# Mixing stage: the transposes of the inversion's incoming rows moved between the making and the use of the carried state

## Chip, core and metric

One of the eight cores of a Trainium2 chip runs the whole program in one launch. The metric is device time in microseconds (us), the median of several executions. TensorE is PE in the profile (PEld its weight loads), VectorE is DVE, ScalarE is ACT, GpSimd is POOL, and SyncE (SP) issues nearly all the transfers.

## The reference, cut to what matters

Input is x, 64 blocks of 128 rows by 256 columns, in fp32. Two layers follow each other; each adds the result of an attention over the 128 rows of a block and then that of a feed-forward part. The feed-forward part of layer 0 is a gated delta rule over sequences of 512 rows with 8 heads of 64, once for each of 4 experts of which a row chooses 2:

```
S = S * exp(g_t)
delta = (v_t - k_t S) * beta_t
S = S + k_t^T delta
o_t = (q_t * scale) S
core = o (weighted over the chosen experts), normed, gated, times Wo
```

A chunked form computes it: inside 128 rows the step by step rule becomes a triangular system of equations. Its 32 x 32 diagonal blocks are inverted ahead of time, and the rest is matrix products and a solve in four block steps. A state of 64 x 64 per head is carried from one chunk to the next.

## The kernel before, in words

Three phases run one after the other: `phase_rows` (layer 0's attention and the projections of the delta rule, with results in scratch memory), `phase_mix` (the delta rule: the mixing stage), and `phase_experts` (layer 1). Only `phase_mix` is touched.

`phase_mix` handles one of the 64 blocks per turn. The chosen rows of a block make two chunks, t = 0 and t = 1, of 128 rows each; chunk 1 starts from the state that chunk 0 leaves. Each engine has its own `turn(it, ...)`, an order written out by hand. Semaphore counts (`Count`, with `at(turn, k)` the value to wait for) tie the engines together; `hold(engine)` is a no-op of its own behind a wait.

TensorE's turn, in order: the four block steps of chunk 0 (`solve`, `pull`, `solve_rest`), with parts of the block before between them (`out_transposed`, `out_rows`, `permuted`); `carry_over`; the transposes `to_systems`; the four block steps of chunk 1, which begin with `solve(it, 1, 0, base1)`, again with other work between them (`from_systems`, `y_transposed`, `project`); and last the `products` of the block that follows.

`carry_over` has three parts:

- **state** (L1324): 32 small matmuls into PSUM banks 0 to 3, which release `state_ps`. ScalarE copies the 128 x 256 result to `c_state` (L1541) and releases `state_ready`.
- **cross** (L1332): 32 matmuls with `c_state`, which release `cross_ps`. VectorE scales the result (`c_from0`, L1785), subtracts it from the values (`c_base1`, L1789), and releases `base1_ready`.
- **ocross** (L1337): 8 matmuls with `c_state`, which release `ocross_ps`. VectorE scales them (`c_o_from0`, L1792).

The trace counts two records for each of these fp32 matmuls: 64, 64 and 16.

The inversion runs IN = 18 blocks ahead of the mixing, a quarter block (4 rows of all systems) a turn. ScalarE lays out what comes in, `b_a_now` (L1511), and releases `a_ready`; TensorE transposes it with 4 full 128 x 128 transposes into PSUM bank 6 (`to_systems`, L1345) and releases `sys_ps`; VectorE takes it from there (`enter`, L1734). Bank 6 held the products of chunk 1 until VectorE's `queries_mixed(it, 1)` (L1673) released `q_ready[1]`. So `to_systems` stands in the 46 turns in which 18 blocks lie ahead (turn 0, and a loop over turns 1 to 45: `entering`); the 18 turns after them have none. In ScalarE's order `stage_systems` (L1511) comes before the last step of chunk 0, and in VectorE's order `queries_mixed(it, 1)` does.

The end of that part of TensorE's turn, as it was:

```
carry_over(it)
pe.wait_ge(q_ready[1].sem, q_ready[1].at(it, 1))
if entering:
    to_systems(it)
pe.wait_ge(inv_in[1].sem, inv_in[1].at(it, 1))
pe.wait_ge(base1_ready.sem, base1_ready.at(it, 1))
hold(pe)
solve(it, 1, 0, base1)
```

The compiler packs waits. In the built program of the kernel before, `inv_in[1]` and `base1_ready` of an entering turn are the two conditions of one waiting instruction, between the last transpose and the first matmul of `solve`. In a turn without `to_systems` three waits stand in a row, and it makes two instructions of them: first one that waits for `base1_ready`, then one that waits for `q_ready[1]` and `inv_in[1]`. In both kinds of turn `state_ready` is a single waiting instruction ahead of cross.

Of the kernel before, what the change touches and what calls it, by code (L numbers as in the profile page):

```python
# [46 lines left out]
def quad(q):  # L47
    return slice(BK * q, BK * q + BK)


def held(q, g):


    return q ^ g
# [45 lines left out]
def hold(engine):  # L100


    engine.nop(nofuse=True)
# [806 lines left out]
def phase_mix(nc, c, dram, NB):  # L910
# [11 lines left out]
    def count(name, per, unit=1, again=False):  # L922
        counts.append(Count(ctx, nc, "c_" + name, per, unit, again))
        return counts[-1]
# [9 lines left out]
    with ctx:  # L934
# [62 lines left out]
        q_ready = [count("q%d_ready" % t, 1) for t in range(2)]  # L997
# [65 lines left out]
        def key_part(q):  # L1063
            return slice(DK * (q % 2), DK * (q % 2) + DK)

        def pair_of(q, g):
            return 2 * g + q // 2
# [7 lines left out]
        def head_cols(k, g):  # L1075
            return slice(HK * k + DK * g, HK * k + DK * g + DK)
# [34 lines left out]
        with nc.Block() as block:  # L1111
# [119 lines left out]
            def _(pe):  # L1231
# [28 lines left out]
                def pull(it, t, k):  # L1260
                    pe.wait_ge(uu_ready.sem, uu_ready.at(it, t * NB_ + k))
                    hold(pe)
                    pull_from(t, k, k - 1).then_inc(rest_ps.sem, 1)

                def solve(it, t, k, src):
                    for q in range(HQ):
                        for g in range(HG):
                            last = mm(solved[quad(held(q, g)), k, g], inv[quad(q), t, NB_ * g + k], src[quad(q), DK * g:DK * g + DK],  # L1268
                                      start=True, stop=True)
                    last.then_inc(solve_ps.sem, 1)  # L1270
# [8 lines left out]
                def out_transposed(it, t):  # L1279

                    pe.wait_ge(pcomp_in[t].sem, pcomp_in[t].at(it, 1))
                    hold(pe)
                    for k in range(NB_):
                        for q in range(HQ):
                            for g in range(HG):
                                place = quad(held(q, g))
                                last = mm(ps[key_part(q), FILL + 2 * (q // 2) + g, P * t + BK * k:P * t + P], uu[place, t, head_cols(k, g)],
                                          q_mix[place, t, g, k, 0:P - BK * k], start=k == 0, stop=True, skip_group_check=True)
                    last.then_inc(oT_ps[t].sem, 1)
# [22 lines left out]
                        last = mm(ps[:, (FILL, 1)[half], 0:D], yT[:, k], wo[:, k], start=k == 2 * half, stop=k == 2 * half + 1)  # L1312
                    last.then_inc(out_ps.sem, 1)

                def carry_over(it):

                    pe.wait_ge(krow_ready.sem, krow_ready.at(it, 1))
                    pe.wait_ge(uu_ready.sem, uu_ready.at(it, NB_))
                    hold(pe)
                    for k in range(NB_):  # L1320
                        for q in range(HQ):
                            for g in range(HG):
                                place = quad(held(q, g))
                                last = mm(ps[key_part(q), 2 * (q // 2) + g, 0:DK], krow_edge[place, head_cols(k, g)], uu[place, 0, head_cols(k, g)],  # L1324
                                          start=k == 0, stop=k == NB_ - 1)
                    last.then_inc(state_ps.sem, 1)
                    pe.wait_ge(state_ready.sem, state_ready.at(it, 1))
                    hold(pe)
                    for k in range(NB_):
                        for g in range(HG):  # L1330
                            for q in range(HQ):
                                last = mm(ps[quad(q), 0, head_cols(k, g)], kqT[key_part(q), 1, 0, pair_of(q, g), BK * k:BK * k + BK],  # L1332
                                          state[key_part(q), q // 2, g], start=True, stop=True)
                    last.then_inc(cross_ps.sem, 1)
                    for pair in range(4):
                        for odd in range(2):
                            last = mm(ps[:, 1 + FILL * odd, DK * pair:DK * pair + DK], kqT[key_part(odd), 1, 1, pair],  # L1337
                                      state[key_part(odd), pair % 2, pair // 2], start=True, stop=True)
                    last.then_inc(ocross_ps.sem, 1)

                def to_systems(it):

                    pe.wait_ge(a_ready.sem, a_ready.at(it, 1))
                    for n in range(SET):
                        last = tr(ps[:, FILL + 2, P * n:P * n + P], a_now[:, n], c["ident"][:])  # L1345
                    last.then_inc(sys_ps.sem, 1)
# [35 lines left out]
                def turn(it, before, following, entering, leaving):  # L1382
                    pe.wait_ge(vs_in[0].sem, vs_in[0].at(it, 1))
                    pe.wait_ge(inv_in[0].sem, inv_in[0].at(it, 1))
                    if before is not None:

                        pe.wait_ge(uu_ready.sem, uu_ready.at(before, 2 * NB_))
                    hold(pe)
                    solve(it, 0, 0, vs[:, 0])
                    pe.wait_ge(k_ready[0].sem, k_ready[0].at(it, 1))  # L1390
                    pull(it, 0, 1)
                    pe.wait_ge(q_ready[0].sem, q_ready[0].at(it, 1))
                    if before is not None:

                        out_transposed(before, 1)
                    solve_rest(it, 0, 1)
                    if before is not None:

                        pe.wait_ge(oT_sb[1].sem, oT_sb[1].at(before, 1))
                        out_rows(before, 0)  # L1400
                    pull(it, 0, 2)
                    products(it, 1)
                    solve_rest(it, 0, 2)
                    if before is not None:
                        out_rows(before, 1)
                    pull(it, 0, 3)
                    if before is not None:
                        pe.wait_ge(tail_in.sem, tail_in.at(before, 2))
                        permuted(before, 0)
                    solve_rest(it, 0, 3)  # L1410
                    if before is not None:
                        permuted(before, 1)
                    pe.wait_ge(kq_in[1].sem, kq_in[1].at(it, 1))
                    carry_over(it)
                    pe.wait_ge(q_ready[1].sem, q_ready[1].at(it, 1))
                    if entering:
                        to_systems(it)

                    pe.wait_ge(inv_in[1].sem, inv_in[1].at(it, 1))
                    pe.wait_ge(base1_ready.sem, base1_ready.at(it, 1))  # L1420
                    hold(pe)
                    solve(it, 1, 0, base1)
                    if leaving:
                        from_systems(it, range(0, 2))

                    pe.wait_ge(k_ready[1].sem, k_ready[1].at(it, 1))
                    pe.wait_ge(ocross_sb.sem, ocross_sb.at(it, 1))
                    pull(it, 1, 1)
                    if leaving:
                        from_systems(it, range(2, SET))  # L1430
                    solve_rest(it, 1, 1)
                    if before is not None:
                        y_transposed(before)
                    pull(it, 1, 2)
                    if before is not None:
                        project(before, 0)
                    solve_rest(it, 1, 2)
                    pull(it, 1, 3)
                    if before is not None:

                        pe.wait_ge(x2_half.sem, x2_half.at(before, 1))
                    if entering:
                        pe.wait_ge(sys_sb.sem, sys_sb.at(it + IN, 1))
                    if leaving:
                        pe.wait_ge(back_sb.sem, back_sb.at(it + OUT, 1))
                    out_transposed(it, 0)
                    solve_rest(it, 1, 3)
                    if before is not None:
                        project(before, 1)
                    if following is not None:  # L1450

                        pe.wait_ge(oT_sb[0].sem, oT_sb[0].at(it, 1))
                        products(following, 0)
# [20 lines left out]
                with pe.Fori(1, NB - IN) as it:  # L1474
                    turn(it, it - 1, it + 1, True, True)
# [1170 lines left out]
```

## Time and profile before

| | |
|---|---|
| median of 3 runs | 4736.17 us (4720.68 to 4751.21) |
| the profiled execution's own time | 4719.73 us |
| its span in the trace | 4717.8 us |
| busy in the span | PE 76%, PEld 55%, DVE 61%, ACT 35%, POOL 38% |
| granted TensorE clock, mean of the run | 0.881 |

Two views serve most. The windows table gives, for stretches of the span, each engine's busy time, then the granted clock (1.00 is 2.4 GHz, 0.50 is 1.2 GHz) and the DMA engines' share. The timeline gives instructions in order of time, merged into groups: start, duration, engine, line, operation, out<-in, shape and count; in brackets the idle time of that engine just before, and what ended it. Ends of matmuls are modelled, so a group of matmuls may seem to begin some 0.07 us before the one ahead of it ends.

### The profile page before, as it was taken

The numbers are of one execution on the slowest core, as the hardware profiler recorded it, in microseconds if no ns is written. First come the engines' busy times: TensorE is split into PE (matmuls) and PEld (weight loads), VectorE is DVE, ScalarE is ACT, GpSimd is POOL, SyncE is SP. The second block draws the span as 40 slices with busy tenths as digits, with TensorE's granted clock in tenths as the row PEclk, the third lists the DMA queues.
The fourth block names the chain that finished last, engine by engine and source line by source line (L and its number), as shares of the span: only waits on it lengthen the run. The fifth ranks groups of instructions, "written<-read, shape, count | busy, mean of one in ns | idle before, by whom it ended". The sixth has DMA issues, their size and how long they took to land. (4 is left out here: it accounts for less than half of the span.)

```text
span 4717.8 us, 186469 instructions
## 1 busy us (share of the span) xinstructions
PE 3580.1 (76%) x74096; PEld 2591.6 (55%) x74097; DVE 2888.6 (61%) x8769; ACT 1632.5 (35%) x4452; POOL 1801.0 (38%) x2082
## 2 busy tenths in 40 slices
PE   6888888888888882688888888888857767776940
PEld 4665555665555661466556565555535555555840
DVE  5655566655566655667667667573327777775533
ACT  2444334443334440223233333222215555552210
POOL 2322222332222334645545455451114444441036
PEclk8888888888888885699999999998879999997975
DMA  2333333333333333455655655545431111112654
GB/s 79 106 118 123 111 112 105 104 115 125 114 110 108 104 106 109 128 180 150 179 167 162 183 168 163 159 145 144 142 86 43 44 44 42 43 44 87 192 156 148
DMA packets 686609, 559.85 MB, mean 119 GB/s; under 512 B 231680, under 2 KB 587136, under 8 KB 686464
## 3 DMA queue, kind: packets, MB, share of 16 engines
q1 hardware_dynamic: 674176, 524.76, 36.8%
q0 software_dynamic: 12288, 33.57, 2.2%
q8 instruction: 40, 0.66, 0.1%
q14 instruction: 105, 0.86, 0.1%
HBM read 295.47 MB, written 262.67 MB: 118 GB/s over the span
## 5 line engine op out<-in xcount | busy, mean ns | idle before, releaser
L534 PE MATMUL a_ps<-a_wqkvg,a_x1nT 128*128 128x512 f32 x1024 | 545.4, 694 | 0.0
L694 POOL TENSOR_TENSOR a_rnorm<-a_ss,minus_half 128x16 f32<-128x16 f32 x64 | 185.6, 2899 | 647.4 <-DVE a_ss L859 647.4
L1489 ACT ACTIVATE c_uu<-c_ps 128x128 f32<-128x128 f32 x512 | 141.3, 276 | 795.5 <-PE c_ps L1268 795.5
L534 PEld LDWEIGHTS a_ps<-a_wqkvg,a_x1nT 128*128 128x128 f32 x1024 | 225.5, 226 | 270.1 <-issue 270.1
L1570 POOL TENSOR_TENSOR c_decay<-c_far,c_to_end 128x384 f32<-128x384 f32 (+2 forms) x192 | 149.6, 805 | 446.9 <-DVE c_q_mix L1673 383.2
L1251 PE MATMUL c_ps<-c_uu,c_k_mix 32*32 32x64 f32 x12288 | 263.5, 235 | 64.1 <-ACT c_uu L1489 45.8
L687 POOL TENSOR_TENSOR a_rstd<-a_var,minus_half 128x2 f32<-128x2 f32 x64 | 44.6, 696 | 587.8 <-DVE a_var L744 587.8
L635 ACT ACTIVATE a_tanh<-a_ps 128x512 f32<-128x512 f32 x256 | 152.2, 595 | 318.0 <-PE a_ps L534 318.0
L1251 PEld LDWEIGHTS c_ps<-c_uu,c_k_mix 32*32 32x32 f32 x12288 | 173.6, 111 | 135.0 <-issue 134.9
L577 PE MATMUL a_ps<-a_pT,a_qk 128*128 128x256 f32 x1024 | 237.5, 385 | 0.0
L2120 ACT ACTIVATE d_probs<-d_probs,d_neg_max 128x128 f32<-128x128 f32 x512 | 198.5, 392 | 104.0 <-DVE d_neg_max L2223 104.0
L1061 DVE TENSOR_TENSOR b_x_sys<-b_x_sys,b_prod_d 128x93 f32<-128x93 f32 (+15 forms) x248 | 225.8, 911 | 3.4
L1052 DVE TENSOR_TENSOR b_prod_d<-b_a_sys,b_x_sys 128x93 f32<-128x93 f32 (+15 forms) x248 | 218.0, 879 | 3.0 <-POOL b_x_sys L1603 1.4
L577 PEld LDWEIGHTS a_ps<-a_pT,a_qk 128*128 128x128 f32 x1024 | 189.5, 190 | 29.5 <-issue 6.3
L1312 PE MATMUL c_ps<-c_wo,c_yT 128*128 128x256 f32 x512 | 163.9, 448 | 41.5 <-ACT c_yT L1505 41.5
L2164 POOL DMA_INDIRECT scratch_sorted_x<-d_x3n,d_row_now x128 | 129.2, 1010 | 155.3 <-DVE d_row_now L2213 132.9
L1061 POOL TENSOR_TENSOR b_x_sys<-b_x_sys,b_prod_p 128x31 f32<-128x31 f32 (+15 forms) x248 | 170.3, 687 | 19.4
L750 DVE TENSOR_SCALAR a_xn<-a_x,a_mv,a_rstd 128x256 f32<-128x256 f32 x128 | 47.1, 410 | 213.2 <-POOL a_rstd L687 213.2
L663 ACT ACTIVATE a_kqT<-a_ps 128x512 f32<-128x512 f32 x256 | 152.8, 597 | 71.0 <-PE a_ps L577 71.0
L1052 POOL TENSOR_TENSOR b_prod_p<-b_a_sys,b_x_sys 128x31 f32<-128x31 f32 (+15 forms) x248 | 162.1, 654 | 30.4 <-DVE b_a_sys L1734 19.6
L2028 PE MATMUL d_ps<-ident,d_probs 128*128 128x128 f32 x512 | 104.4, 340 | 79.9 <-POOL d_probs L2181 79.4
L2525 POOL DMA_INDIRECT e_tile_x<-scratch_sorted_y,e_now x64 | 61.0, 953 | 264.5 <-DVE e_now L2567 245.3
(357 smaller groups left out, 9507.7 us busy)
## 6 DMA issues: line engine op xcount, KB each, us to landing
scratch_kqT<-a_kqT SPq DMA_DIRECT2D x128, 512.0 KB
c_kqT<-scratch_kqT SPq DMA_DIRECT2D x128, 512.0 KB, 4.1
scratch_vs<-a_vs SPq DMA_DIRECT2D x64, 512.0 KB
c_vs<-scratch_vs SPq DMA_DIRECT2D x128, 256.0 KB, 4.2
c_far<-scratch_reach SPq DMA_DIRECT2D x256, 96.0 KB, 2.3
e_tile_x<-scratch_sorted_x SPq DMA_DIRECT2D x160, 128.0 KB, 2.2
scratch_sorted_y<-e_tile_y SPq DMA_DIRECT2D x40, 512.0 KB, 3.0
scratch_gate<-a_gate SPq DMA_DIRECT2D x64, 256.0 KB
```

Of the source, the lines that this page charges most:

```text
L534: last = mm(ps[:, u, bank], x1nT[:, u, k], wqkvg[:, n, k], start=k == 0, stop=k == 1)
L577: last = mm(ps[:, u, n % 3, R * q:R * q + R], qk[:, u, which, P * pair:P * pair + P], pT[:, u], start=True, stop=True)
L635: a.activation(tanh[:, u, n], ps[:, u, bank], ACT.Tanh, scale=0.5).then_inc(tanh_ready.sem, 1)
L663: a.activation(dst, ps[:, u, n % 3], ACT.Copy).then_inc(perm_sb.sem, 1)
L694: chain.done(g.tensor_tensor(rnorm[:, u], ss[:, u], c["minus_half"][:, 0:2 * H], ALU.pow))
L1052: engine.tensor_tensor(p, factor, row, ALU.mult).then_inc(steps.sem, 1)
L1061: engine.tensor_tensor(below, below, p, ALU.subtract).then_inc(steps.sem, 1)
L1251: last = mm(pulled[quad(q), k, g], k_mix[place, t, g, at:at + BK], uu[place, t, head_cols(j, g)], start=j == 0, stop=j == k - 1)
L1312: last = mm(ps[:, (FILL, 1)[half], 0:D], yT[:, k], wo[:, k], start=k == 2 * half, stop=k == 2 * half + 1)
L1489: a.activation(uu[:, t, block_cols(k)].rearrange("p (g d) -> p g d", d=DK), solved[:, k], ACT.Copy).then_inc(uu_ready.sem, 1)
L1570: last = g.tensor_tensor(decay[:, :, :, at:at + n], far[:].rearrange("p t (g s) -> p t g s", g=HG)[:, :, :, at:at + n], near[:, :, :, k:k ...
L2120: last = a.activation(probs[:, side, h], probs[:, side, h], ACT.Exp, bias=neg_max[:, h:h + 1], accum_out=psum[:, h:h + 1])
```

## The change

In entering turns the four transposes stand no longer behind ocross but inside `carry_over`, between the state matmuls and the wait for `state_ready`. Their own two waits move with them (`q_ready[1]`, and `a_ready` inside `to_systems`). The wait for `q_ready[1]` behind `carry_over` stays. No instruction is added or removed but the second wait for `q_ready[1]`; no other engine's order changes.

```diff
-                def carry_over(it):
+                def carry_over(it, entering):
...
                     last.then_inc(state_ps.sem, 1)
+                    if entering:
+                        pe.wait_ge(q_ready[1].sem, q_ready[1].at(it, 1))
+                        to_systems(it)
                     pe.wait_ge(state_ready.sem, state_ready.at(it, 1))
                     hold(pe)
...
-                    carry_over(it)
+                    carry_over(it, entering)
                     pe.wait_ge(q_ready[1].sem, q_ready[1].at(it, 1))
-                    if entering:
-                        to_systems(it)
```

## Rows read from the trace of the kernel before

**Rows 1.** Windows by stage: busy us of each engine, clock, DMA share, GB/s

```profile
core 0: us, PE busy (x) PEld busy (x) DVE busy (x) ACT busy (x) POOL busy (x), PEclk, DMA share, GB/s
...
1927.00:2050.00 123.00, 102.71 (x3309) 72.12 (x3303) 78.13 (x153) 32.03 (x72) 60.50 (x79) 0.81 0.45 127
...
2400.00:2800.00 400.00, 340.32 (x12262) 240.30 (x12268) 273.94 (x580) 122.43 (x272) 206.97 (x276) 0.97 0.57 168
...
3230.00:3460.00 230.00, 188.70 (x6355) 131.26 (x6352) 84.62 (x221) 48.03 (x125) 37.15 (x41) 0.84 0.45 130
```

**Rows 2.** Timeline, an entering turn of the loop, from the state copy on

```profile
2600.08 0.38 ACT L1541 ACTIVATE c_state<-c_ps 128x256 f32<-128x256 f32 x1 [0.25 <-PE c_ps L1324]
...
2600.58 0.96 PEld L1332 LDWEIGHTS c_ps<-c_state,c_kqT 64*32 64x32 f32 x64 [0.67 <-issue]
...
2600.61 1.10 PE L1332 MATMUL c_ps<-c_state,c_kqT 64*32 64x64 f32 x64 [0.57 <-ACT c_state L1541]
...
2601.64 1.11 PE L1337 MATMUL c_ps<-c_state,c_kqT 64*128 64x64 f32 x16
...
2602.66 0.69 DVE L1789 TENSOR_TENSOR c_base<-c_vs,c_from 128x512 f32<-128x512 f32 x1
...
2602.68 0.66 PE L1345 MATMUL c_ps<-ident,b_a_now 128*128 128x128 f32 x4
...
2603.42 0.21 PEld L1268 LDWEIGHTS c_ps<-c_base,c_inv 32*32 32x32 f32 x16 [0.33 <-issue]
2603.45 0.34 PE L1268 MATMUL c_ps<-c_base,c_inv 32*32 32x64 f32 x16
```

**Rows 3.** Timeline, turn 1: the transposes, base1, the start of solve

```profile
1961.07 0.69 DVE L1789 TENSOR_TENSOR c_base<-c_vs,c_from 128x512 f32<-128x512 f32 x1
1961.18 0.42 PEld L1345 LDWEIGHTS c_ps<-ident,b_a_now 128*128 128x128 f32 x4
1961.18 0.66 PE L1345 MATMUL c_ps<-ident,b_a_now 128*128 128x128 f32 x4
...
1961.83 0.21 PEld L1268 LDWEIGHTS c_ps<-c_base,c_inv 32*32 32x32 f32 x16 [0.23 <-issue]
1961.86 0.34 PE L1268 MATMUL c_ps<-c_base,c_inv 32*32 32x64 f32 x16
```

**Rows 4.** Timeline, turns without the transposes: an inner one, and the last

```profile
3096.27 1.10 PE L1332 MATMUL c_ps<-c_state,c_kqT 64*32 64x64 f32 x64 [0.56 <-ACT c_state L1541]
...
3098.22 0.69 DVE L1789 TENSOR_TENSOR c_base<-c_vs,c_from 128x512 f32<-128x512 f32 x1
...
3099.14 0.21 PEld L1268 LDWEIGHTS c_ps<-c_base,c_inv 32*32 32x32 f32 x16 [0.87 <-issue]
3099.17 0.34 PE L1268 MATMUL c_ps<-c_base,c_inv 32*32 32x64 f32 x16 [0.77 <-DVE c_base L1789]
...
3449.21 0.69 DVE L1789 TENSOR_TENSOR c_base<-c_vs,c_from 128x512 f32<-128x512 f32 x1
...
3450.16 0.34 PE L1268 MATMUL c_ps<-c_base,c_inv 32*32 32x64 f32 x16 [0.76 <-DVE c_base L1789]
```

**Rows 5.** Timeline, turn 1: what frees the transposes, and seams around transposes

```profile
1953.03 1.08 ACT L1511 ACTIVATE b_a_now<-b_a_in 128x512 f32<-128x512 f32 x1
1953.13 0.67 DVE L1673 TENSOR_TENSOR c_q_mix<-c_ps,c_decay 128x192 f32<-128x192 f32 x3
...
1954.40 0.66 PE L1293 MATMUL c_ps<-ident,c_oT 128*128 128x128 f32 x4
1954.98 0.18 PEld L1251 LDWEIGHTS c_ps<-c_uu,c_k_mix 32*32 32x32 f32 x16 [0.17 <-issue]
...
1957.64 0.91 PE L1324 MATMUL c_ps<-c_uu,c_krow_edge 32*64 32x64 f32 x64
```

**Rows 6.** Timeline, turn 0, where TensorE runs at 1.2 GHz

```profile
1927.86 1.93 PE L1332 MATMUL c_ps<-c_state,c_kqT 64*32 64x64 f32 x64 [0.57 <-ACT c_state L1541]
...
1930.64 0.69 DVE L1789 TENSOR_TENSOR c_base<-c_vs,c_from 128x512 f32<-128x512 f32 x1
1931.62 0.71 PEld L1345 LDWEIGHTS c_ps<-ident,b_a_now 128*128 128x128 f32 x4
1931.62 1.11 PE L1345 MATMUL c_ps<-ident,b_a_now 128*128 128x128 f32 x4
...
1932.66 0.46 PE L1268 MATMUL c_ps<-c_base,c_inv 32*32 32x64 f32 x16
```

**Rows 7.** Windows around a fall of the clock (columns as in rows 1)

```profile
2447.50:2449.00 1.50, 0.57 (x40) 0.27 (x22) 1.13 (x4) 0.28 (x1) 1.19 (x5) 1.00 0.64 194
...
2450.50:2452.00 1.50, 0.07 (x8) 0.10 (x15) 0.48 (x2) 0.55 (x1) 0.10 (x1) 0.59 0.03 11
```

## The prediction

> **What bounds the kernel now.** I read the windows by stage first. The mixing stage runs from about 1914 to 3460 us, and no engine fills it: TensorE is the busiest with 340 of 400 us in its middle, VectorE has 274, the transfers 0.57 of the DMA engines' time, and the clock is near full there, 0.97, lower only at the ends of the stage, 0.81 and 0.84 [rows 1]. So the stage is bound by a relay: TensorE hands to ScalarE or VectorE, which hand back, and TensorE's fixed order fills the gaps as far as it can. What counts at a gap is which of two things ends it: the partner's result, or TensorE's own other work. That is what the timeline shows, so I read it next, for an entering turn, for turns without the transposes, and for turn 0.
>
> In an entering turn [rows 2] TensorE idles 0.57 us between the state matmuls and cross. The copy of the state ends at 2600.46, and cross's first weight load starts 0.12 us later, its first matmul 0.15 us later. Then cross, ocross and the four transposes run without a gap until 2603.34. Meanwhile VectorE finishes base1 at 2603.35, and solve's first weight load starts 0.07 us after that, its first matmul 0.10 us after. Is it base1 or the end of the transposes that sets this start? The two nearly coincide, but turn 1 [rows 3] parts them a little: there base1 ends at 1961.76 and the transposes at 1961.84; solve again starts 0.10 us after base1, but only 0.02 us after the transposes, where it is 0.11 us in rows 2. The start follows base1. TensorE's transposes are already hidden under VectorE's two operations, with next to nothing to spare: behind other full transposes the next weight load starts 0.08 us before their modelled end [rows 5], so from 2603.26 on TensorE was ready, 0.16 us before it went on.
>
> **The change, part by part.** Counts: 45 loop turns and turn 0; the 18 later turns have no transposes and don't change.
>
> *The moved waits.* `q_ready[1]` and `a_ready` are long satisfied: `b_a_now` is complete at 1954.11 and `c_q_mix` at 1953.80, and the state matmuls end at 1958.55 [rows 5]. Both producers also stand ahead, in their engines' orders, of results that the state matmuls or the steps before them need. Nothing new waits there: 0 us. VectorE, next to use the transposes, comes to them later than in either place.
>
> *The transposes in the state gap.* Four take 0.66 us, and the next group may begin 0.58 us after they start, the distance from 1954.40 to 1954.98 [rows 5]. They would start 0.07 us before the modelled end of the state matmuls (the same seam as everywhere in rows 2), at 2599.97 in the terms of rows 2 (2600.61 less 0.57, less 0.07). That frees TensorE at 2600.55. The state copy lets cross's weight loads go at 2600.58. So they just fit, with 0.03 us to spare, and cross starts when it did: 0 us. The bounds: if the wait behind transposes wakes as quickly as the one ahead of solve does (0.07 in place of 0.12 us), cross comes 0.03 us earlier; if none of the transposes hid there, it would come 0.58 us later. I take 0, since both neighbours of the seam are measured.
>
> Here the Trainium skill has a rule that speaks against the change (TensorE: Matmul & The Clock Gate, Part 3): weight loads overlap running matmuls only where they use other row groups, and a full transpose uses all of them. By it cross's first load would wait for the true end of the last transpose; if that is the modelled end, 2600.63, cross is 0.05 us later, 2.3 us over 45 turns, as an estimate. Rows 5 show a 32-row load 0.08 us ahead of that modelled end, so either the overlap exists or the modelled end is late; I leave it out of the sum.
>
> *The gap ahead of solve.* Cross, from0 and base1 keep their times, ocross ends at 2602.75, and TensorE now idles until base1 is there. One could stop at "nothing changes". But the turns without transposes already have exactly this order of TensorE's instructions, ocross and then the three waits, and in them solve starts later after base1: base1 ends at 3098.91, the weight load starts 0.23 us and the matmul 0.26 us after it; in the last turn, base1 ends at 3449.90 and the matmul starts 0.26 us after [rows 4]. I looked at all 18, of which these are two, and all have 0.26; all entering turns of the loop that I looked at have 0.10, in either place that base1 ends. The idle time isn't the reason, since cross also starts after more than half a microsecond of it with only 0.15 us [rows 2]. The packing of the waits fits: two conditions in one instruction there, `base1_ready` and then a second waiting instruction here, so that after the release one more instruction must be worked through. The change puts three waits in a row into the entering turns as well. So each pays 0.26 less 0.10 = 0.16 us: **45 x 0.16 = 7.2 us**. The bounds are 0 (the old wake-up stays) and 0.16 (what the 18 turns show); I take 0.16, as the same code.
>
> Does the 0.16 us reach the end? Behind solve come ScalarE's copy, pull, VectorE's remainder, solve_rest, each started by the one before; no engine works ahead of it at that point, so I let it pass in full. Where a turn later waits for a transfer a part could be swallowed, so 7.2 is the upper side of this term.
>
> *Turn 0.* At 1.2 GHz the transposes take 1.11 us and are not hidden: base1 is ready at 1931.33 and solve starts only at 1932.66 [rows 6]. Moved, they begin at 1927.22, free TensorE 1.04 us later at 1928.26, and cross starts 0.40 us later than 1927.86. Base1 then ends at 1931.73; solve starts at the later of 1931.99 (base1 plus 0.26) and 1932.02 (the old start of the transposes plus 0.40): 0.64 us earlier. Once: **-0.6 us**.
>
> *Sum:* +7.2 - 0.6 = +6.6 us on the profiled execution's own time, 4719.7 (its span is 4717.8, with 1.9 us around it, which don't change): 4726.3. That execution lies near the low end of the three runs; on their median, 4736.2, the forecast is **4742.8 us**, 0.14% slower. A change within 1% is about what a measurement of this kernel can tell from no change.
>
> **The rivals.**
>
> *Not slower: both places hide the transposes, and solve wakes as before.* The wake-up of 0.26 us would then belong to something else of the late turns. Against it stands that all 18 have it, the unrolled last turn too. Only turn 0's gain is left: 4736.2 - 0.6 = 4735.6.
>
> *The state gap is gained.* If the end of the transposes set solve's start today, filling the 0.57 us of idleness ahead of cross would bring solve forward by all of it: 45 x 0.57 = 25.7 us, and 4710.5. It decides if solve's start moves with the transposes; rows 2 and 3 show it move with base1. Little speaks for it.
>
> *The transposes don't hide under the state copy.* The margin is 0.03 us. If cross's loads, queued behind `state_ready`, can't be made ready while transposes run, up to 0.58 us a turn stand on the path, and solve's 0.16 as well: 45 x 0.74 = 33.3 us, 4769, 0.7% slower. It decides from where cross's first matmul starts more than 0.15 us after the copy's end.
>
> *The clock falls.* A longer idle stretch now stands ahead of solve, 0.7 to 0.8 us in place of about 0.1. The clock did fall around 2450.5, where TensorE was busy for 0.57 us of one window and 0.07 us of another [rows 7]. At 1.2 GHz solve starts 5.33 us after the state copy's start of 1927.33 (0.38 + 0.15 us before 1927.86) in turn 0, against 3.37 us in rows 2 [rows 2, 6]: 45 x 1.96 = 88 us, 4824, 1.9% slower. It decides if the stretch from cross to solve makes the clock fall in most turns. The turns of rows 4 have just such a stretch of 0.77 us, and cross there lasts 1.10 us as in rows 2, at full clock; and the gap ahead of cross goes, so that TensorE's idle time in the turn hardly changes.
>
> **How the numbers follow.** Chances: the forecast 0.70 (4742.8), both hidden 0.15 (4735.6), the gap gained 0.04 (4710.5), not hidden under the copy 0.07 (4769), the clock 0.04 (4824). The three runs scatter by 15 us to each side of their median, more than the first two cases differ. Around the forecast that gives 4728 to 4758. I take the range from 4718, the second case less its scatter, to 4762, which leaves out the gained gap, most of the unhidden case and the clock. Slower by over 1% is the clock case, 0.04; faster by over 1% would need 47 us, nearly twice the gained gap: 0.01; within 1%: 0.95.
>
> **What the profile after would show.** Right: in loop turns, four L1345 matmuls from 0.11 us before the state copy starts; L1332 still 0.15 us after the copy's end; from0 and base1 at the same distance from the copy; ocross followed by an idle stretch of 0.7 to 0.8 us; L1268 on c_base starting 0.26 us after base1's end. Wrong would be L1332 starting later than 0.2 us after the copy (the third rival), L1268 still 0.10 us after base1 (the first), or cross groups of nearly 2 us (the clock). The forecast also fails if the 0.16 us a turn are swallowed before the turn's end, or if the packing of the waits comes out otherwise than in the late turns.

## The result, and the profile after

The changed kernel takes 4778.5 us (median of 8 runs, 4771.3 to 4796.2); the kernel before took 4742.8 us in 8 runs (4720.7 to 4751.2). The ratio is 1.0085, 95% interval 1.0066 to 1.0103: 0.85% slower, 36 us at the medians, where 6.6 us were forecast.

Around the moved transposes the timeline of the changed kernel is what the prediction drew. This is the turn that answers to [rows 2]; lines behind L1326 have shifted by 3, and by 1 from L1416 on.

```profile
2606.69 0.66 PE L1348 MATMUL c_ps<-ident,b_a_now 128*128 128x128 f32 x4
2606.79 0.38 ACT L1542 ACTIVATE c_state<-c_ps 128x256 f32<-128x256 f32 x1 [0.25 <-PE c_ps L1324]
...
2607.29 0.97 PEld L1335 LDWEIGHTS c_ps<-c_state,c_kqT 64*32 64x32 f32 x64 [0.18 <-issue]
...
2607.32 1.10 PE L1335 MATMUL c_ps<-c_state,c_kqT 64*32 64x64 f32 x64
...
2608.35 1.11 PE L1340 MATMUL c_ps<-c_state,c_kqT 64*128 64x64 f32 x16
...
2609.37 0.69 DVE L1790 TENSOR_TENSOR c_base<-c_vs,c_from 128x512 f32<-128x512 f32 x1
...
2610.29 0.21 PEld L1268 LDWEIGHTS c_ps<-c_base,c_inv 32*32 32x32 f32 x16 [0.97 <-issue]
2610.32 0.34 PE L1268 MATMUL c_ps<-c_base,c_inv 32*32 32x64 f32 x16 [0.86 <-DVE c_base L1790]
```

The transposes begin 0.10 us before the copy and fit under it; cross starts 0.15 us after the copy's end, as before; base1 ends at 2610.06, and solve starts 0.26 us behind it (0.10 before). TensorE has nothing for 0.86 us ahead of solve. All 45 entering turns of the loop show this, with 0.26 to 0.29 us at solve; the idle time ahead of it is 0.74 to 0.89 us, 0.86 in most. Turn 0 too: copy at 1928.42, solve at 1933.10, 4.68 us apart where it was 5.33 [rows 6].

What the prediction hadn't in its sum is in the windows by stage, PE alone (busy time and count, granted clock, DMA share, GB/s), to be set against [rows 1]. The changed kernel:

```profile
core 0: us, PE busy (x), PEclk, DMA share, GB/s
2050.00:2400.00 350.00, 304.55 (x10209) 0.88 0.54 162
2400.00:2800.00 400.00, 344.70 (x11877) 0.91 0.55 163
3020.00:3230.00 210.00, 178.10 (x5868) 0.85 0.48 142
3230.00:3460.00 230.00, 190.19 (x6290) 0.83 0.49 143
```

And two windows of the kernel before that [rows 1] doesn't have:

```profile
2050.00:2400.00 350.00, 298.36 (x10720) 0.97 0.58 170
3020.00:3230.00 210.00, 174.31 (x6194) 0.93 0.52 154
```

From 2400 to 2800 us the clock was 0.97 and is 0.91. In the same 400 us TensorE is busy 4 us longer with 385 records fewer: each takes longer. The state copies, one a turn, show where the time goes. From turn 0 to turn 46, the changed kernel:

```profile
1928.42 0.38 ACT L1542 ACTIVATE c_state<-c_ps 128x256 f32<-128x256 f32 x1 [1.57 <-PE c_ps L1324]
...
3076.71 0.38 ACT L1542 ACTIVATE c_state<-c_ps 128x256 f32<-128x256 f32 x1 [0.25 <-PE c_ps L1324]
```

And the kernel before:

```profile
1927.33 0.38 ACT L1541 ACTIVATE c_state<-c_ps 128x256 f32<-128x256 f32 x1 [1.57 <-PE c_ps L1324]
...
3021.88 0.38 ACT L1541 ACTIVATE c_state<-c_ps 128x256 f32<-128x256 f32 x1 [0.25 <-PE c_ps L1324]
```

The 46 entering turns took 1148.3 us in place of 1094.6 in these two executions: 53.7 us more, 1.17 a turn, of which 0.16 is solve's start. (The traced execution of before, 4719.7 us, is one of its fastest and that of after, 4790.6, one of its slowest: the traces, 71 us apart, show about twice the difference of the medians.)

One turn shows how. The windows of the changed kernel, counted from the state copy at 2169.9; columns as in [rows 1]:

```profile
2170.00:2174.50 4.50, 3.49 (x118) 2.81 (x117) 3.23 (x7) 0.60 (x2) 1.64 (x1) 1.00 0.28 87
2174.50:2178.00 3.50, 3.21 (x71) 1.98 (x57) 3.01 (x5) 1.79 (x3) 2.09 (x4) 0.50 0.74 221
2178.00:2181.50 3.50, 3.47 (x92) 2.26 (x99) 1.70 (x4) 0.28 (x1) 3.27 (x5) 0.53 0.54 197
```

And the kernel before, from its state copy at 2176.8:

```profile
2176.80:2181.30 4.50, 3.67 (x118) 2.98 (x118) 3.24 (x7) 0.61 (x2) 1.64 (x1) 1.00 0.26 87
2181.30:2184.80 3.50, 2.55 (x72) 1.76 (x58) 2.77 (x5) 1.68 (x3) 2.46 (x4) 1.00 0.67 171
```

In the 3.5 us that follow, TensorE does the same 71 or 72 records, but with a busy time of 3.21 us at 1.2 GHz where it was 2.55 us at 2.4 GHz. The clock fell 4.5 us behind the state copy, behind the stretch from ocross on that has lost the transposes.

I counted such falls over the whole stage: runs of half-microsecond windows with a granted clock under 0.75, sorted by how long after the last state copy they begin. In the 46 entering turns the kernel before has 3 falls that begin 4 to 9 us behind the copy, the changed one 33; falls 14 us or more behind it are 14 and 11. The time at 1.2 GHz goes from 67 to 259 us (without the slow stretch in which turn 0 begins). The falls at 4 to 9 us are of two kinds: some begin up to 6.3 us behind the copy, behind the stretch that lost the transposes but ahead of TensorE's next long gap, the one before `project`; the others begin after that gap, 7.1 to 7.7 us behind the copy in these two kernels. The kernel before has 0 and 3 of them, the changed one 19 and 14.

In the 18 late turns, which never had transposes and are the same in both kernels, there are 14 and 15 falls at 4 to 9 us. Even so the time at 1.2 GHz there is about 103 us in one trace and 154 in the other. So some 50 us between two traces can be chance; the 192 us of the entering turns are well above that.

### The profile page after: what moved, and what is told of

It is laid out like the page before. It is cut to its first block and busy times, and to the rows that moved or that the text cites. A ratio compares the mean times of both kernels' runs of the same rounds, so it can differ in the third digit from the quotient of the medians.

```text
span 4788.7 us, 186515 instructions
## 1 busy us (share of the span) xinstructions
PE 3655.6 (76%) x74096; PEld 2635.2 (55%) x74097; DVE 2885.3 (60%) x8769; ACT 1635.3 (34%) x4452; POOL 1795.9 (38%) x2082
## 5 line engine op out<-in xcount | busy, mean ns | idle before, releaser
L1251 PE MATMUL c_ps<-c_uu,c_k_mix 32*32 32x64 f32 x12288 | 277.6, 251 | 59.0 <-ACT c_uu L1490 36.3
L1312 PE MATMUL c_ps<-c_wo,c_yT 128*128 128x256 f32 x512 | 201.6, 532 | 33.7 <-ACT c_yT L1506 33.7
L1268 PE MATMUL c_ps<-c_rest,c_inv 32*32 32x64 f32 x6144 | 144.2, 248 | 24.5 <-DVE c_rest L1681 22.3
```

Of the source, the lines that this page charges most:

```text
L1251: last = mm(pulled[quad(q), k, g], k_mix[place, t, g, at:at + BK], uu[place, t, head_cols(j, g)], start=j == 0, stop=j == k - 1)
```

## The experiments

My theory, the **empty stretch**: behind ocross TensorE has only short groups with gaps between them, and the transposes filled the largest gap; without them TensorE is idle so often there that the clock falls. Rivals: the **wake-up**, the 0.16 us by which solve starts later, is what tips the clock, or is a cost of its own only; and **density**: the clock falls since the gap ahead of cross is now filled. "At its old place" below means behind `carry_over`'s ocross, ahead of solve.

**Two kernels part the wake-up from the transposes.** First, the kernel before with three waits in a row ahead of solve:

```diff
                     if entering:
                         to_systems(it)
+                        pe.wait_ge(q_ready[1].sem, q_ready[1].at(it, 1))
```

> The kernel before, its transposes at their old place, with a second wait for q_ready[1] behind them, so that three waits stand in a row ahead of solve, as in the changed kernel. Wake-up theory: solve starts 0.26 us after base1 in place of 0.10, 45 x 0.16 = 7.2 us slower than before, ratio 1.0015, and the granted clock stays as before (0.97 in the middle of the mixing stage). Theory that the later wake-up is itself what lets the clock fall: clock about 0.90 in the stage and a ratio near 1.0085. Theory of the empty stretch (the clock falls because TensorE has nothing between ocross and solve): as the wake-up theory, since the transposes still fill 0.58 us of the stretch.

Measured: 4745.2 us against 4739.1, ratio 1.0017 (1.0003 to 1.0031). Its timeline shows the wake-up alone:

```profile
2541.29 0.69 DVE L1790 TENSOR_TENSOR c_base<-c_vs,c_from 128x512 f32<-128x512 f32 x1
...
2541.31 0.66 PE L1345 MATMUL c_ps<-ident,b_a_now 128*128 128x128 f32 x4
...
2542.24 0.35 PE L1268 MATMUL c_ps<-c_base,c_inv 32*32 32x64 f32 x16 [0.27 <-DVE c_base L1790]
```

The transposes end at 2541.97, base1 at 2541.98, and solve starts 0.26 us later. So neither idleness nor a missing transpose makes the wake-up long: it is the third wait in the row. The waiting instructions stand in the traces too (queue of the weight loads). The one that waits for `base1_ready` alone is there in the 18 late turns of the kernel before, and in all 64 turns of this one:

```profile
L1420 PEldq EVENT_SEMAPHORE  x18: 51/51/51, 3025.8 to 3449.9; - x18
L1421 PEldq EVENT_SEMAPHORE  x64: 51/51/51, 1932.7 to 3479.2; - x64
```

The changed kernel has it 64 times as well. The late wake-up costs 0.17%, 8 us, near the forecast 7.2, though the interval allows 1.4 to 14.7. The mean clock stays (0.875), with 7 falls behind the copy; that is 4 more than before, and the 50 us more at 1.2 GHz are no more than two traces can differ by.

Second, the changed kernel without the third wait:

```diff
                     carry_over(it, entering)
-                    pe.wait_ge(q_ready[1].sem, q_ready[1].at(it, 1))
+                    if not entering:
+                        pe.wait_ge(q_ready[1].sem, q_ready[1].at(it, 1))
```

> The changed kernel without the second wait for q_ready[1] in the entering turns, so that solve wakes as in the kernel before. Solve should start 0.10 us after base1. Empty-stretch theory: the clock still falls in most entering turns (stage at about 0.90); only the 7.2 us of wake-up come back: ratio to before 1.007. Theory that the wake-up is what tips the clock: clock back to 0.97, ratio 1.000. Density theory (the clock falls because the transposes stand in the gap ahead of cross): as the empty-stretch theory.

Measured: 4786.3 us, ratio 1.0097 (1.0072 to 1.0122), no faster than the changed kernel, and 39 falls. The wake-up is short again:

```profile
2656.37 0.69 DVE L1791 TENSOR_TENSOR c_base<-c_vs,c_from 128x512 f32<-128x512 f32 x1
...
2657.16 0.35 PE L1268 MATMUL c_ps<-c_base,c_inv 32*32 32x64 f32 x16 [0.70 <-issue]
```

Solve starts 0.10 us after base1, behind 0.70 us of idleness. That the wake-up tips the clock has fallen. The 7 us that should have come back can't be seen: the mean clock was 0.859 in six executions against 0.862 in eight of the changed kernel, a difference that the scatter between executions (0.853 to 0.864, and 0.857 to 0.867) doesn't rule out as chance. The 39 falls are those of this kernel's slowest execution (4814.7 us), so they don't show that it has more falls than the changed kernel.

**Filling the stretch again.** Four or two more transposes of the same rows at the old place, into a free PSUM bank; nothing reads them:

```diff
                     pe.wait_ge(q_ready[1].sem, q_ready[1].at(it, 1))
+                    if entering:
+                        for n in range(4):      # range(2) in the second kernel
+                            tr(ps[:, FILL + 3, P * n:P * n + P], a_now[:, n], c["ident"][:])
```

> The changed kernel with four more transposes of the same rows at the old place, into PSUM bank 7, their results unused. TensorE has work in both gaps, and solve wakes as in the kernel before. Empty-stretch theory: the falls 4 to 8 us behind the state copy are gone, clock in the stage 0.97, ratio to before 1.000 or a little less. Density theory (work in the gap ahead of cross is what lowers the clock): the falls stay or grow, ratio 1.0085 or more.

> The changed kernel with two more transposes at the old place, results unused: half of the filling (0.28 us) and the early wake-up. Empty-stretch theory: fewer falls of the clock than in the changed kernel and at least as many as in the kernel before; clock in the stage between 0.90 and 0.97, ratio between 1.000 and 1.006. If the filling doesn't matter: as with none, 1.007.

Measured: four give 4740.5 us, ratio 1.0002 (0.9986 to 1.0018), 8 falls; two give 4746.2 us, 1.0016 (0.9998 to 1.0033), 17 falls. The whole loss is gone with four, although TensorE has more to do and the gap ahead of cross stays filled (density falls), and half the filling leaves falls between. With four, no fall begins up to 6.3 us behind the copy (19 in the changed kernel), and 8 begin after the gap ahead of `project` (14). These kernels have more work, not only work elsewhere; the next one has the same work as the changed kernel. PE windows with four:

```profile
2050.00:2400.00 350.00, 306.60 (x10821) 0.98 0.58 171
2400.00:2800.00 400.00, 349.00 (x12370) 0.97 0.58 168
```

**The transposes ahead of the state matmuls**, so that neither gap holds them:

```diff
                 def carry_over(it, entering):
+                    if entering:
+                        pe.wait_ge(q_ready[1].sem, q_ready[1].at(it, 1))
+                        to_systems(it)
...
                     last.then_inc(state_ps.sem, 1)
-                    if entering:
-                        pe.wait_ge(q_ready[1].sem, q_ready[1].at(it, 1))
-                        to_systems(it)
```

> The changed kernel with the four transposes moved further forward, ahead of the state matmuls: nothing in the gap ahead of cross, nothing in the stretch ahead of solve. There they stand on the path: 46 x 0.58 = 27 us, by either theory. Empty-stretch theory: the clock falls behind the state copy as in the changed kernel (about 33 times in the 46 entering turns), so that its 0.85% come on top: ratio to before 1.012 to 1.015. Density theory (the filled gap ahead of cross is what lowers the clock): few falls there, as in the kernel before, and a ratio of 1.007 with the wake-up.

Measured: 4776.0 us, ratio 1.0062 (1.0044 to 1.0081), 24 falls and 168 us at 1.2 GHz. The falls come though the gap ahead of cross is empty, which speaks against density once more; but they are fewer than the 33 (24, 12 of each kind). The time is below what the empty-stretch theory expected (1.012 to 1.015) and is the one that density expected (1.007), so here the falls decide between the two and the time doesn't. The place of the transposes further ahead matters in a way that my theory doesn't give.

**Filling where the kernel before is itself empty.** If the theory holds, the kernel before can be made faster by work that nobody reads. First, four transposes of Wo in the 18 late turns:

```diff
                     if entering:
                         to_systems(it)
+                    else:
+                        for n in range(4):
+                            tr(ps[:, FILL + 3, P * n:P * n + P], wo[:, n, 0:P], c["ident"][:])
```

> The kernel before, its transposes at their old place, with four transposes of the Wo weights (results unused) at the same place in the 18 late turns, which have none. In the kernel before the clock falls 14 times 4 to 9 us behind the state copy of those 18 turns. Empty-stretch theory: most of these falls go, and the wake-up shortens by 0.16 us a turn. In the entering turns some 190 us more at 1.2 GHz cost 57 us between the kernels before and after, 0.3 us for each; some 90 us less here would give 27 us, with the wake-up 30 us: ratio to before 0.994. If the late turns' clock falls for another reason (less work of VectorE and GpSimd in them), only the wake-up is gained: 0.999 to 1.000.

Measured: 4731.8 us against 4742.7, ratio 0.9979 (0.9965 to 0.9993): a gain, but a third of what I expected and hardly more than the wake-up alone would give (0.999 to 1.000). The late turns keep 10 of their 14 falls behind the copy, in a trace of this kernel's slowest execution (4749.0 us). So what makes the clock fall in the late turns is mostly not the missing transposes. The expectation took 57 us as the cost between the kernels before and after; the state copies give 53.7, and some 7 of them are the wake-up. Then, on top, three behind the first solve of a turn:

```diff
                     solve(it, 0, 0, vs[:, 0])
+                    if before is not None:
+                        for n in range(3):
+                            tr(ps[:, FILL + 1, P * n:P * n + P], wo[:, n, 0:P], c["ident"][:])
```

> As the one before, and in each turn but the first also three unused transposes behind the first solve of chunk 0, where TensorE waits 0.5 us for ScalarE and where the kernel before has 0.5 us of idleness ahead of it as well; 19 falls of the clock in the kernel before begin 14 us or more behind the state copy, right after that place. Empty-stretch theory: those falls go too, some 60 us at 1.2 GHz less, 18 us: ratio to before 0.990. If filling stands on the path instead (three take 0.43 us at full clock and more at half), up to 63 x 0.1 us of loss, and no gain beyond the first fill's: 0.994 to 0.996.

Measured: 4713.7 us, ratio 0.9933 (0.9915 to 0.9951). The falls 14 us or more behind the copy go from 19 to 6 over all turns (18 to 6 if one that begins 31 us behind the last copy, past the stage, is left out), as expected; the ratio lies between what the two theories gave, 0.990 and 0.994.

**How far the stretch reaches.** Four fillings ahead of `project`, on the kernel with both fills and, alone, on the changed kernel:

```diff
                     pull(it, 1, 2)
                     if before is not None:
+                        for n in range(4):
+                            tr(ps[:, FILL, P * n:P * n + P], wo[:, n, 0:P], c["ident"][:])
                         project(before, 0)
```

> As the kernel with both fills (the kernel before, four unused transposes ahead of the solve of chunk 1 in the late turns, three behind the first solve of chunk 0), and also four unused transposes ahead of project, where TensorE waits 0.7 us for ScalarE's copy of yT, some 6 us behind the state copy. Empty-stretch theory, widened: the falls 4 to 9 us behind the state copy come from all idle time from ocross to project together; 20 of them are left with both fills, and most should go: mean clock above 0.89, and at 3.1 us for each 0.001 of mean clock (the slope over all runs so far) another 15 to 25 us: ratio to before 0.988 to 0.991. If only the gap directly ahead of solve counts: as with both fills, 0.993.

> The changed kernel, its stretch ahead of solve left empty, with four unused transposes ahead of project instead, about 3 us further on. Widened theory (idle time from ocross to project adds up): the falls become fewer, mean clock about 0.872 to 0.876 against 0.862 in the changed kernel, ratio to before 1.000 to 1.003. If only the gap directly ahead of solve counts: clock 0.862 and 1.0085 as in the changed kernel.

Measured: on both fills 4699.1 us against 4744.2, ratio 0.9909 (0.9888 to 0.9931); on the changed kernel 4757.3 us, 1.0029 (1.0015 to 1.0042). Filling a gap some 4 us further on takes back about two thirds of the loss, so the gap ahead of solve isn't all that counts. I had expected fewer falls in the last kernel, and its trace has 35 at 4 to 9 us. But they are others: 34 begin up to 6.3 us behind the copy, ahead of the filled gap (19 in the changed kernel), and 1 begins after it (14). The filling can't reach back to the first kind. Of the turns without one it leaves the second kind in 1 of 12, where the changed kernel has it in 14 of 27. The falls are also shorter, and those 14 us on go from 11 to 5: in all 182 us at 1.2 GHz in place of 259. That the second kind grew from 3 to 14 when the gap ahead of solve was emptied, with the gap ahead of `project` as it was, is what speaks for the two gaps working together. With three fills the entering turns have 3 falls left of 17, and none at 4 to 9 us; the late turns keep 10 of 14. The timeline of the kernel with three fills shows that filled gap, of which 0.18 us is left:

```profile
2663.60 0.65 PE L1443 MATMUL c_ps<-ident,c_wo 128*128 128x128 f32 x4
2664.44 1.13 PE L1312 MATMUL c_ps<-c_wo,c_yT 128*128 128x256 f32 x4 [0.18 <-ACT c_yT L1513]
```

And its PE windows, at full clock in the entering turns and at 0.97 in the first late ones (from 3006 us on):

```profile
2050.00:2400.00 350.00, 312.08 (x11024) 1.00 0.58 171
2400.00:2800.00 400.00, 356.59 (x12442) 0.99 0.59 173
3020.00:3230.00 210.00, 182.35 (x6315) 0.97 0.55 160
```

This kernel is faster than both kernels of the study, by 0.9% and 1.7%.

**All executions together.** For 155 timed executions the mean granted clock is listed. Over them, one straight line with an offset for each kernel fits: 3.1 us for each 0.001 of mean clock, with a scatter of 3.3 us around it; the 63 runs of the kernel before alone give the same slope, from 0.881 (4722.2 us) to 0.869 (4764.8 us). So most of that kernel's scatter goes with the clock. Falls are from one trace each, entering turns only; the one or two that some kernels have between 9 and 14 us are left out of the counts but not of the time. The traces are not all of typical executions: that of before is one of its fastest, those of the change, the early wake-up and the late fill are among their kernels' slowest. The mean clock is over all executions and doesn't suffer from this.

| kernel | ratio | mean clock | clock difference at 3.1 us for each 0.001, us | left at equal clock, us | falls at 4 to 9 us, 14 us on | us at 1.2 GHz |
|---|---|---|---|---|---|---|
| before | 1 | 0.8753 | 0 | 0 | 3, 14 | 67 |
| the change | 1.0085 | 0.8620 | +41 | -2 | 33, 11 | 259 |
| late wake-up | 1.0017 | 0.8753 | 0 | +4 | 7, 16 | 117 |
| early wake-up | 1.0097 | 0.8588 | +51 | -5 | 39, 20 | 359 |
| four refilled | 1.0002 | 0.8763 | -3 | +1 | 8, 11 | 72 |
| two refilled | 1.0016 | 0.8732 | +6 | -1 | 17, 13 | 146 |
| late fill | 0.9979 | 0.8782 | -9 | +2 | 7, 17 | 110 |
| both fills | 0.9933 | 0.8847 | -29 | +1 | 9, 4 | 79 |
| ahead of state | 1.0062 | 0.8715 | +12 | +21 | 24, 10 | 168 |
| three fills | 0.9909 | 0.8912 | -49 | +6 | 0, 3 | 14 |
| project fill | 1.0029 | 0.8728 | +8 | +8 | 35, 5 | 182 |

The clock column is as large as the change's whole loss. What is left at equal clock is rough, since the slope within single kernels runs from 2.3 to 3.7 us for each 0.001 and is 4.9 in the six executions with three fills; only transposes put squarely on the path (+21) stand out. The 7 us of wake-up can't be read from this column: the kernels with it have -2, +4, +8 and +21, the changed kernel without it -5.

## Why the prediction was wrong

- **What bounds the stage**, a relay in which solve's start follows base1: right; with four transposes more in the stretch nothing got slower.
- **Moved waits, and the transposes under the state copy**: right to 0.01 us; cross starts when it did, 0.15 us after the copy. The weight-load rule that I left out of the sum shows no cost: cross's first load starts 0.12 us after the copy, as before, and 0.06 us ahead of the modelled end of the transposes.
- **The gap ahead of solve, 0.16 us a turn**: right for the start of solve, and for the reason. What it costs in the end is less sure: the late wake-up alone costs 8 us (1.4 to 14.7 by the interval) where 7.2 were forecast, but taking it out of the changed kernel gave nothing that can be measured. The idle stretch is 0.86 us, not 0.7 to 0.8: that was copied from the late turns, while rows 2 give 2603.35 + 0.26 - 2602.75 = 0.86.
- **Turn 0**: solve 0.65 us earlier, 0.64 forecast.
- **The clock: the step that failed.** The sum had no term for it, and I gave it 0.04 as a rival. The argument against it was that the late turns [rows 4] have the same idle stretch and run cross at full clock. But cross stands ahead of the stretch; I never read the granted clock behind it. There the trace of before held the answer: of its 18 turns with this order of work, 14 falls begin 4 to 9 us behind the state copy. Carried over to 46 turns that gives 46 x 14 / 18 = 36 falls; the changed kernel has 33, where the kernel before had 3. That the two numbers agree so well is partly luck: filled at the same place, the entering turns go back to 8 falls, but the late turns keep 10 of 14. The other half of the argument, that TensorE's idle time in the turn hardly changes, is true and beside the point, since what changed is how it is spread.
- **The rival's own price, 88 us**, was wrong too: it assumed cross to solve at 1.2 GHz, in every turn. The measured price is 41 us, from the mean clock's fall of 0.0133 at 3.1 us for each 0.001.
- **The range**: its lower end was to be 4735.6 less the scatter of 15, which is 4720.6 and not 4718. Nothing hangs on it.

The empty stretch as cause, in the entering turns, is shown by filling it again (four, and in part two), by taking the wake-up away without effect, and by the falls that stay when the same transposes stand ahead of the state matmuls. Filling other gaps raises the clock too. Open are why moving the transposes ahead of the state matmuls brings fewer falls than moving them between, why the kernel filled ahead of `project` has 34 falls of the first kind where the changed one has 19, why the late turns keep most of theirs, and whether the 0.16 us a turn reach the end of the changed kernel.

## What to carry to other kernels

In a stage where TensorE runs at full clock with short idle gaps all over, moving work from one gap to another is not free even if both gaps hide it: read the granted clock in fine windows for some microseconds behind the place that loses the work, and look for turns that lack that work already. Unused transposes in gaps where TensorE waits anyway can pay for themselves, as they did here (0.9%). Count the waits in a row ahead of a critical instruction: a third one made it start 0.16 us later in each turn here, though it had long been satisfied. And before reading a count from one trace, see where its execution lies among all of its kernel.

## What the hardware showed that I hadn't expected

The clock fell though no gap of TensorE in the changed turn was longer than 0.9 us: in the turn shown it was busy 3.49 of 4.50 us ahead of the fall, and in the turn of the kernel before, without a fall, 3.67 us. That is one turn of each, and no threshold. Transposes count for the clock: all fillings were transposes, and four of them took the falls from 33 to 8. The Trainium skill (TensorE: Matmul & The Clock Gate, Part 4) says that the full clock doesn't engage for transposes, which don't count as busy in the same way. These runs say otherwise for fp32 transposes of 128 x 128 among matmuls: the mean clock went from 0.862 to 0.876 with four of them. Whether they count as much as matmuls, no run shows. And a satisfied wait wasn't free where the compiler made it a second instruction behind the one that ends last: 0.26 us from release to matmul against 0.10.
